# Transformer layer in fp32: masks, Wq and Wo prepared in another order around the first products

### What is the reference?

```python
def layer(x):
    x = x + attn(layernorm(x))
    return x + ffn(layernorm(x))

def attn(X):                                    # b=8, t=512, 256
    Q, K, V = X @ Wq, X @ Wk, X @ Wv            # 16, 4, 4 heads of 64
    K, V = repeat(K, 4), repeat(V, 4)
    M = causal & ((j < 4) | (j >= i - 63))
    exp = where(M, exp(Q*scale @ K.T - rowmax), 0)
    return (exp / sum(exp)) @ V @ Wo            # heads joined, 1024 -> 256

def ffn(x):
    h = gelu((layernorm(x)*g1 + b1n) @ ternary(w1).T + b1)
    return (layernorm(h)*g2 + b2n) @ ternary(w2).T + b2
```

### What does the change do?

- The masks are built at the start of VectorE's work; only the four additions that join their halves stay behind the statistics of x.
- ScalarE copies the high parts of Wk and of the first half of Wq (query heads' first pair) ahead of its evacuations of x, and those of the second half and of Wv behind them. VectorE subtracts the low part of the first half behind its evacuations of x, and the rest behind the evacuation of the keys' product.
- The keys' product is the first job behind the transpositions of x (before: the first query product).
- Wo is split by quarters: high parts in rounds 0 and 1 of the first batch, low parts in rounds 1 and 2.
- Wo's loads are issued from SyncE's queue, behind a wait for Wq's landing and ahead of the small vectors; its staging tile has a place of its own (shared with the ternary weights, written later).

```diff
@@ -79,6 +79,8 @@
         wv_hi, wv_lo = (sb(f"wv_{s}", [P, KD, NKV * HD], F32R) for s in ("hi", "lo"))
         wo_hi, wo_lo = (sb(f"wo_{s}", [P, KO, D], F32R) for s in ("hi", "lo"))
         w_raw = [sb(f"w_raw{i}", [P, KF * D]) for i in range(2)]
+        with ExitStack() as first_use:
+            st_wo = sb("st_wo", [P, KO, D], scope=first_use)
         t1T = sb("t1T", [P, KD, HID], F32R)
         t2T = sb("t2T", [P, KF, D], F32R)
         xn = sb("xn", [P, NQ, D])
@@ -120,7 +122,6 @@
             st_wq = sb("st_wq", [P, KD, NH * HD], scope=setup)
             st_wk = sb("st_wk", [P, KD, NKV * HD], scope=setup)
             st_wv = sb("st_wv", [P, KD, NKV * HD], scope=setup)
-            st_wo = sb("st_wo", [P, KO, D], scope=setup)
 
         attn = ExitStack()
         with attn:
@@ -290,7 +291,12 @@
 
         LAST_WRITER = (1, 4, 6, 8)
 
+
+        PRE_AT = {4: [("X", 0, 1), ("X", 1, 1)], 5: [("K", 0, 1), ("Q", 0, 1)], 6: [("Q", 1, 1)],
+                  7: [("Q", 2, 1), ("V", 0, 1)], 8: [("Q", 3, 1), ("V", 1, 1)]}
+
         ORDER = [j for d in range(ROUNDS) for j in JOBS_AT[d]]
+        PRE_ORDER = [j for d in PRE_AT for j in PRE_AT[d]]
         HI_ORDER = [j for j in ORDER if j[0] in "XF"]
 
         ACT_JOBS = [j for j in ORDER if j[0] == "Q" and j[1] not in (3, 7)]
@@ -309,10 +315,10 @@
             return b[0] * per_batch + (b[1] * per_batch + offset)
 
         def jobs_of(phase, d):
-            return [j for j in JOBS_AT[d] if has(phase, j[2])]
+            return PRE_AT.get(d, []) if phase == PRE else [j for j in JOBS_AT[d] if has(phase, j[2])]
 
         def job_offset(phase, job):
-            n = [j for j in ORDER if has(phase, j[2])].index(job)
+            n = (PRE_ORDER if phase == PRE else [j for j in ORDER if has(phase, j[2])]).index(job)
             return n + (JOBS if phase == PRE else NEXT_JOBS if phase == FIRST else
                         FIRST_JOBS - PREV_JOBS + (LAST_JOBS if phase == DRAIN else NEXT_JOBS))
 
@@ -415,6 +421,14 @@
         @block.sync
         def _(sp):
             sp.dma_start(x_all[:, 0:NQ, :], x_tiles[:, 0:NQ, :]).then_inc(x_loaded, 16)
+
+
+            sp.wait_ge(aw_loaded[1], 16)
+            for pair in range(2):
+                for a in range(2):
+                    sp.dma_start(st_wo[a * HD:(a + 1) * HD, REP * pair:REP * (pair + 1), :],
+                                 Wo.rearrange("(p a j d) n -> p a d j n", p=2, a=2, j=REP)[pair, a])\
+                      .then_inc(aw_loaded[3], 16)
             with nc.allow_non_contiguous_dma(reason="per-partition vectors of the layer norms"):
                 sp.dma_start(lnb1[:, :], ln1_b.rearrange("(k p) -> p k", p=P)).then_inc(v_loaded, 16)
                 sp.dma_start(lnb2[:, :], ln2_b.rearrange("(k p) -> p k", p=P)).then_inc(v_loaded, 16)
@@ -563,26 +577,20 @@
             for i, (dst, src) in enumerate(((st_wk, Wk), (st_wq, Wq), (st_wv, Wv))):
                 act.dma_start(dst[:, :, :], src.rearrange("(k p) n -> p k n", p=P)).then_inc(aw_loaded[i], 16)
 
-
-            for pair in range(2):
-                for a in range(2):
-                    act.dma_start(st_wo[a * HD:(a + 1) * HD, REP * pair:REP * (pair + 1), :],
-                                  Wo.rearrange("(p a j d) n -> p a d j n", p=2, a=2, j=REP)[pair, a])\
-                       .then_inc(aw_loaded[3], 16)
-
-            def weight_hi_part(i):
+            def weight_hi_part(i, part=0):
+
                 hi, src = ((wk_hi, st_wk), (wq_hi, st_wq), (wv_hi, st_wv), (wo_hi, st_wo))[i]
                 act.wait_ge(aw_loaded[i], 64 if i == 3 else 16)
                 if i == 1:
                     for k in range(KD):
-                        for pair in range(2):
-                            last = act.activation(query_columns(hi, k, pair, False), query_columns(src, k, pair, True),
-                                                  ACT.Copy)
+                        last = act.activation(query_columns(hi, k, part, False), query_columns(src, k, part, True), ACT.Copy)
                 else:
-                    last = act.activation(hi[:, :, :], src[:, :, :], ACT.Copy)
+                    rows = slice(2 * part, 2 * part + 2)
+                    last = act.activation(hi[:, rows, :], src[:, rows, :], ACT.Copy)
                 last.then_inc(hi_ready, 1)
 
             weight_hi_part(0)
+            weight_hi_part(1, 0)
 
             def hi_part(phase, b, job):
                 kind, i, _ = job
@@ -659,9 +667,12 @@
                         exps(b, 2 * d + 1)
                     if has(phase, 0 if d >= 1 else -1):
                         pt_part(b, d - 1)
-                    if phase == PRE and d == 4:
-                        weight_hi_part(1)
+                    if phase == PRE and d == 5:
+                        weight_hi_part(1, 1)
                         weight_hi_part(2)
+                    if phase == FIRST and d < 2:
+                        weight_hi_part(3, 2 * d)
+                        weight_hi_part(3, 2 * d + 1)
 
             def transposed_hi(n, t):
                 if active(n, t):
@@ -708,7 +719,7 @@
                 gelu(0, 1)
                 rows_hi(0, 2)
 
-            batch_ring(act, body, drain, lambda: weight_hi_part(3))
+            batch_ring(act, body, drain)
             tile_loop(act, step, 2)
 
         @block.vector
@@ -731,17 +742,18 @@
                 ins.then_inc(dve_step, 1)
                 dve.wait_ge(dve_step, steps[0])
 
-            def weight_lo_part(i):
+            def weight_lo_part(i, part=0):
+
                 lo, hi, src = ((wk_lo, wk_hi, st_wk), (wq_lo, wq_hi, st_wq), (wv_lo, wv_hi, st_wv),
                                (wo_lo, wo_hi, st_wo))[i]
-                dve.wait_ge(hi_ready, i + 1)
+                dve.wait_ge(hi_ready, (1, 2, 4, 5)[i] + part)
                 if i == 1:
                     for k in range(KD):
-                        for pair in range(2):
-                            ins = dve.tensor_tensor(query_columns(lo, k, pair, False), query_columns(src, k, pair, True),
-                                                    query_columns(hi, k, pair, False).bitcast(F32), ALU.subtract)
+                        ins = dve.tensor_tensor(query_columns(lo, k, part, False), query_columns(src, k, part, True),
+                                                query_columns(hi, k, part, False).bitcast(F32), ALU.subtract)
                 else:
-                    ins = dve.tensor_tensor(lo[:, :, :], src[:, :, :], hi[:, :, :].bitcast(F32), ALU.subtract)
+                    rows = slice(2 * part, 2 * part + 2)
+                    ins = dve.tensor_tensor(lo[:, rows, :], src[:, rows, :], hi[:, rows, :].bitcast(F32), ALU.subtract)
                 ins.then_inc(lo_ready, 1)
 
             def abs_sums(i):
@@ -889,6 +901,8 @@
                     last = dve.tensor_scalar(mask_low[:, 2 + r, SINK:P], dist[:, SINK:P], SINK + 0.0 + QB // 2 * r, MASKED,
                                              ALU.is_lt, ALU.mult)
                 last.then_inc(masks_half, 1)
+
+            def join_masks():
                 dve.wait_ge(masks_half, 1)
                 for r in range(2):
                     for mask, low in ((mask_first, r), (mask_block, 2 + r)):
@@ -915,10 +929,14 @@
                 step_link(dve.tensor_scalar(scale1[:, lo:hi], f_r1[:, lo:hi], winv[:, 0:1], None, ALU.mult))
 
             def body(phase, b):
+                if phase == PRE:
+                    build_masks()
                 for d in range(ROUNDS):
                     for of, batch, job in late_jobs_before(phase, b, d):
                         if job not in ACT_JOBS:
                             lo_part(of, batch, job)
+                    if phase == PRE and d == 5:
+                        weight_lo_part(1, 0)
                     if has(phase, 0):
                         mask_and_max(b, 2 * d)
                         mask_and_max(b, 2 * d + 1)
@@ -936,15 +954,18 @@
                         for tile in LN_ROUNDS[d]:
                             token_stats(b, tile)
                     if phase == PRE and d == 1:
-                        build_masks()
+                        join_masks()
                     if has(phase, 1) and d in XN_ROUNDS:
                         for tile in XN_ROUNDS[d]:
                             normalise(b, tile)
                     if phase == PRE and d == 3:
                         weight_lo_part(0)
-                    if phase == PRE and d == 4:
-                        weight_lo_part(1)
+                    if phase == PRE and d == 5:
+                        weight_lo_part(1, 1)
                         weight_lo_part(2)
+                    if phase == FIRST and d in (1, 2):
+                        weight_lo_part(3, 2 * d - 2)
+                        weight_lo_part(3, 2 * d - 1)
                     if phase == FIRST and d in SUM_ROUNDS:
                         abs_sums(SUM_ROUNDS.index(d))
                     if phase == LAST and d in TERN_ROUNDS:
@@ -959,7 +980,6 @@
```

(7 more changed lines are left out.)

### Where does the old version spend its time?

The page is one execution under the profiler, slowest core; times in us unless marked ns, Lnnn a source line. Parts: engine busy times, 40 slices in busy tenths (PEclk is TensorE's granted clock), DMA queues, the critical chain, the costliest instruction groups (busy, mean ns, idle before and its releaser), DMA issues.

```text
span 672.2 us, 16738 instructions
## 1 busy us (share of the span) xinstructions
PE 621.5 (92%) x4860; PEld 523.6 (78%) x4860; DVE 479.7 (71%) x2276; ACT 497.8 (74%) x1602; POOL 302.2 (45%) x346
## 2 busy tenths in 40 slices
PE   1879899999999999999999999987889999999996
PEld 1657687888788778788878878866667999999995
DVE  5466867657757766775775776587846888888884
ACT  3278676877777687687777768554666999999994
POOL 1143324333343342433434333353325878787874
PEclk9999999999999999999999999997988999999999
DMA  7126201001000100100100010012000000000000
GB/s 196 35 64 206 94 10 48 1 5 33 15 4 18 30 0 7 45 0 5 33 15 4 17 31 0 7 55 65 1 1 0 24 31 23 31 23 31 25 32 32
DMA packets 23600, 21.86 MB, mean 33 GB/s; under 512 B 4928, under 2 KB 22800, under 8 KB 23568
## 3 DMA queue, kind: packets, MB, share of 16 engines
q1 hardware_dynamic: 21664, 18.85, 9.0%
q10 hardware_dynamic: 1904, 2.62, 1.4%
HBM read 10.23 MB, written 4.19 MB: 21 GB/s over the span
## 4 chain that ended last, share of the span: by engine, by line
PE 61%; ACT 16%; DVE 13%; issue 7%; DMA 1%; DVEq 1%; SPq 1%; ACTq 0%
ACT probs L615 13%; PE ps_job L1063 8%; PE ps_job L1064 7%; PE ps_job L1065 7%; PE ps_score L1082 5%; PE ps_y L1112 5%; PE ps_pt L1093 5%; PE ps_z L1197 5%; PE ps_z L1198 4%; PE ps_o L1197 4%; PE ps_o L1198 4%; PE ps_th L1208 4%; DVE xn L874 3%; ACT y_hi L637 2%; DVE probs L834 1%
## 5 line engine op out<-in xcount | busy, mean ns | idle before, releaser
L615 ACT ACTIVATE probs<-probs,neg_max 120x128 f32<-120x128 f32 (+3 forms) x544 | 207.0, 383 | 129.0 <-DVE neg_max L834 129.0
L525 POOL TENSOR_TENSOR probs<-probs,row_rec 120x512 f32<-120x512 f32 (+1 forms) x144 | 135.3, 960 | 291.8 <-DVE row_rec L845 291.8
L834 DVE CUSTOM_DVE_ANT_0 probs<-ps_score,mask_block 120x128 f32<-120x128 f32 (+1 forms) x416 | 92.6, 281 | 15.2 <-issue 14.9
L615 ACT ACTIVATION_READ_ACCUMULATOR probs<-probs,neg_max 120x1 f32 (+2 forms) x544 | 102.7, 189 | 0.0
L550 POOL TENSOR_TENSOR q<-w_raw,gain 128x1024 f32<-128x1024 f32 x32 | 77.2, 2414 | 44.3 <-ACT w_raw L675 44.3
L1112 PE MATMUL ps_y<-pt,v_all 128*64 128x240 f32 (+3 forms) x576 | 72.0, 371 | 13.0 <-ACT pt L627 8.0
L1063 PE MATMUL ps_job<-wo_hi,y_hi 128*128 128x256 f32 x256 | 78.2, 306 | 2.6 <-DVE x_all L812 2.6
L1082 PE MATMUL ps_score<-kb,q 64*120 64x128 f32 (+3 forms) x1088 | 77.6, 281 | 1.8 <-DVE neg_max L834 1.5
L1082 PEld LDWEIGHTS ps_score<-kb,q 64*120 64x120 f32 (+2 forms) x1088 | 64.3, 180 | 16.7 <-issue 9.4
L1064 PE MATMUL ps_job<-wo_lo,y_hi 128*128 128x256 f32 x256 | 72.6, 284 | 0.0
L1065 PE MATMUL ps_job<-wo_hi,y_lo 128*128 128x256 f32 x256 | 72.4, 283 | 0.0
(11 more groups left out here) (143 smaller groups left out, 1483.1 us busy)
## 6 DMA issues: line engine op xcount, KB each, us to landing
x_all<-in_L_attn_X_dram SPq DMA_DIRECT2D x8, 512.0 KB, 3.9
out_dram<-pt SPq DMA_DIRECT2D x32, 128.0 KB, 1.7
w_raw<-in_L_ffn_w_dram SPq DMA_DIRECT2D x2, 1024.0 KB, 7.0
v_all<-v_st SPq DMA_DIRECT2D x16, 112.0 KB
st_wq<-in_L_attn_Wq_dram ACTq DMA_DIRECT2D x1, 1024.0 KB, 8.1
st_wo<-in_L_attn_Wo_dram ACTq DMA_DIRECT2D x4, 256.0 KB, 10.4
v_all<-v_st SPq DMA_DIRECT2D x16, 64.0 KB
v_all<-v_all SPq DMA_DIRECT2D x56, 4.0 KB
```

What stands on the lines that cost most here:

```text
L525: pool.tensor_tensor(p, p, row_rec[0:un.rows, un.slot, 0:2 * un.groups].unsqueeze(2) .to_broadcast([un.rows, 2 * un.groups, un.keys]), ALU ...
L615: last = act.activation(p, p, ACT.Exp, scale=-1.0, bias=neg_max[0:un.rows, un.slot, 2 * r + g:2 * r + g + 1], accum_out=row_sum[0:un.rows, ...
L834: last = dve.tensor_tensor_reduce(probs[0:un.rows, u // 2 % 3, un.slot, group, 0:un.keys], ps_score[g][0:un.rows, col:col + un.keys], mask ...
```

### How fast was the old version?

| what | value |
|---|---|
| measured time, median of 3 runs | 675.75 us (675.66 to 675.84) |
| profiled execution: its own time | 674.0 us |
| profiled execution: its span | 672.2 us |
| TensorE (PE) busy over the span | 621.5 us, 92% |
| VectorE (DVE) / ScalarE (ACT) / GpSimd (POOL) busy | 479.7 / 497.8 / 302.2 us |
| 0 to 19.3 us: PE / DVE / ACT busy | 2.41 / 12.01 / 5.59 us |
| 19.3 to 30 us: PE / DVE / ACT busy | 10.41 / 2.27 / 3.80 us |
| 30 to 45 us: PE / DVE / ACT busy | 12.68 / 10.88 / 9.39 us |
| 84 to 160 us: PE / DVE / ACT busy | 75.02 / 53.19 / 56.76 us |

### What was expected?

The prediction took the set-up's chain over VectorE and ScalarE, not TensorE, to bound the kernel where the change acts. From 675.75 us, 7.0 saved less 2.4 given back nets 4.6, perhaps some tenths more: 671.0 us, range 669.3 to 673.3.

### Faster or slower?

About level: a run takes 0.33% less time than it did.

| | before | changed |
|---|---|---|
| median of 12 runs each, side by side | 674.46 us (673.58 to 675.97) | 672.51 us (671.28 to 673.47) |
| ratio of the changed kernel to before | | 0.9967, 95% interval 0.9957 to 0.9976 |
| span of the profiled execution | 672.2 us | 670.0 us |

The change makes the kernel faster by 0.33%, about 2.2 us; the forecast, 671.0 against 675.75, was 0.70%.

A forecast was written before the change was run, and what follows sets the result against it.

The forecast's parts named there:

- Masks built while x is in flight: Set-up, VectorE: xn waited behind the masks though its power was done at 8.52; building them earlier takes 1.5 us off.
- Wq around the evacuations of x: Set-up: with Wq's halves before and behind x's evacuations, xt_lo ends at about 13.3 for 19.14; 5.9 us off, masks included.
- The hope for some tenths from a TensorE with less of a pause: Set-up, before the keys' product: a shorter TensorE pause may add some tenths of a us to the gain.
- Wo out of the set-up: End of the set-up: Wo's low part and a short copy held the first masked maxima about 1.1 us; that goes.
- The saving up to the first exponentials: Whole set-up: masks, Wq and Wo together take 7.0 us off.
- Wo's low quarters are fully on the path: First batch's rounds: ScalarE waits 1.93 us for VectorE there, so the four low quarters give back about 2.4 us.
- ScalarE's high quarters: First batch's rounds: four quarters of Wo on ScalarE, about 0.5 us each, fit into its waits.
- The way to a slower kernel: SyncE's queue, Wo ahead of x's second batch: landing 8 us late stalls the first round, 679 us; chance of slower 0.03.
- The net of the forecast: Whole kernel: 7.0 us saved in the set-up less about 2.4 given back in the rounds, 4.6 us.

### Why was the prediction right in direction and twice too large in size?

The main cause of the outcome: the set-up's chain became shorter, the first exponentials began 6.39 us earlier, and Wo's low part, moved into the first batch's rounds 1 and 2, took 4.0 us of it back. Against a kernel with Wo's split in the set-up, whose round 2 is 0.09 us shorter, it is 4.1: 2.4 for its own work and 1.7 by waiting for GpSimd. That leaves 2.4 us in round 3 and 2.2 in the span; 672.51 us against 674.46, ratio 0.9967 (0.9957 to 0.9976). With the split of Wo alone put back into the set-up the kernel's span was 667.0 us, 3.0 less than the changed kernel's 670.0, and its timed ratio 0.9943 (0.9931 to 0.9956).

The measured time lies in the forecast's range in part by luck. Counted from the 675.75 us that the forecast started from, the range of 669.3 to 673.3 is a gain of 2.5 to 6.5 us, and the measured gain, 2.2, is below it; but the kernel before took 674.46 us beside the changed one, 1.3 less than those 675.75.

- **Masks built while x is in flight, 1.5 us: nearly right, 1.4.** xn began at 8.69 us, before at 10.08 in the timeline; the forecast took 10.16 from the chain of waits. Building them ended as x landed, and their joining lay under GpSimd's power (the reciprocal roots for xn).
- **Wq around the evacuations of x, 5.9 us with the masks: nearly right.** The first product began at 13.66 us for 19.28, 5.62 earlier; the first scores 5.42 earlier. The power took 1.19 us for 1.03. The hope for some tenths from a TensorE with less of a pause failed: nine matmuls of 512 columns began about 0.43 us after one another before the step dropped to 0.23, one more than before. Later in the kernel the step is 0.43 us where the granted clock reads 0.50; here it reads 1.00, so what set the slow start is left open.
- **Wo out of the set-up, 1.1 us: right.** From the first scores to the first exponentials the lead grew from 5.42 to 6.39 us, 0.97; with Wo's split put back into the set-up of the changed kernel they began 1.17 us later, at 27.41 for 26.24.
- **The saving up to the first exponentials, 7.0 us: 6.39.** The missing 0.6 is 0.3 up to the first product (0.1 of it in the masks), 0.2 for the ninth slow matmul, and 0.1 in Wo's step.
- **Wo's low quarters are fully on the path: right. Their price, 2.4 us: wrong, 4.0.** This is the term that was mis-sized. It was taken from the same subtraction in the set-up, where GpSimd was idle. In the rounds the quarters stand a little over 1 us behind the reciprocals, and the reciprocals release two multiplications of GpSimd. The first quarter of each round began 0.07 and 0.11 us after the second multiplication and ran 1.54 and 1.52 us, where 0.68 is its time alone. With the multiplications left out, the pair took 1.28 us for 2.14, and the quarters cost each of the two rounds 1.2 us in place of 2.05.
- **ScalarE's high quarters, put at 0.5 us each, fit into its waits: right.** They took 0.62 each, round 0 kept the whole lead, and ScalarE still waited 0.89 us for VectorE at the start of round 1.
- **The way to a slower kernel, a late second batch of x: did not occur.** That load was issued at 15.3 us, before at 16.2, and the rows show no wait for it.

What would have shown the term beforehand is in the kernel before: its xn, 128x256 from SBUF to SBUF, took 1.38 us for four in the set-up, but 1.41 us for two in rounds 2 and 3, the same place behind the reciprocals, beside GpSimd's multiplications:

```profile
48.39 1.41 DVE L874 TENSOR_SCALAR xn<-x_all,moments,rstd 128x256 f32<-128x256 f32 x2
48.55 2.15 POOL L525 TENSOR_TENSOR probs<-probs,row_rec 120x512 f32<-120x512 f32 x2 [3.33 <-DVE row_rec L845]
```

The Trainium skill, SBUF — State Buffer, section Who interferes with whom, says that a VectorE instruction with two SBUF inputs contends with a GpSimd instruction that reads SBUF, that the port pair the two engines share is an exclusive lock, and that the order of issue decides which of them blocks. The traces agree in both directions for Wo's low quarters, which have two inputs in SBUF: the quarter that came second ended 0.55 us after GpSimd's multiplication had ended, and GpSimd's power, when it came while the quarters ran, took 1.46 us for 1.01 with Wo in the set-up.

The net of the forecast, 4.6 us, less 1.7 for the blocked quarters and 0.6 for the set-up is 2.3, beside 2.2 us in the spans.

### What carries over to other kernels?

Price moved work at its new place, not at its old one: see which engine is released just ahead of it and whether the two can run together; here the same subtraction was 0.68 us alone and 1.5 behind GpSimd's start. Moved 3.1 and 4.7 us further ahead within the same rounds, into VectorE's own waits for ScalarE, it was free: rounds 1 and 2 kept the whole lead, and the ratio was 0.9926 (0.9913 to 0.9939), though round 4 then gave back 1.6 us. And work taken from an idle set-up to a busy round is only a gain if it fits into a wait there: in the set-up Wo's split cost 1.2 us of delay, in the rounds 4.1.

### What did the runs show of the hardware?

- A blocked VectorE instruction shows no idle time: its duration contains the wait (0.68 us became 1.54 us). Only its minimum and maximum beside each other, or the other engine's row, show it. By the profile's waits VectorE was never idle for GpSimd there.
- GpSimd is blocked in turn: with its multiplications left out, its copy of the keys ran beside VectorE's xn and Wo's low quarters and took 1.86 us, against 0.50 with VectorE idle in the set-up of the kernel before, and 0.49 beside VectorE's maxima.
- SyncE's queue issued small SBUF to SBUF moves at about 0.69 us each (19 of them and nothing else from 33.95 to 47.0 us, in the kernel with the low quarters moved ahead). Once rounds 1 and 2 lost nothing, TensorE waited for them, about 0.7 us past its other operand.
- At a granted clock of 0.50 eight products of 240 columns took 1.87 us, at 1.00 1.03 us, and products of 512 columns began 0.43 us after one another, at 1.00 0.23. Such a stretch of about 3.3 us came once in the early rounds of every kernel here; it cost nothing where VectorE was the last to be ready, and by an estimate 0.9 us (1.6 less the 0.7 of the wait) behind TensorE's wait for the moves.
